# Gate's first-layer rows moved into the FIR stage, and the store of the triangular inverses split in two

**Profiler page.** The page is one execution under the profiler, slowest core; times in us unless marked ns, Lnnn a source line. Parts: engine busy times, 40 slices in busy tenths (PEclk is TensorE's granted clock), DMA queues, the critical chain, the costliest instruction groups (busy, mean ns, idle before and its releaser), DMA issues. The chain is left out here.

```text
span 1965.4 us, 46097 instructions
## 1 busy us (share of the span) xinstructions
PE 1382.1 (70%) x17598; PEld 1004.8 (51%) x17598; DVE 1393.2 (71%) x3157; ACT 1016.3 (52%) x1945; POOL 485.3 (25%) x373
## 2 busy tenths in 40 slices
PE   3688887888028516999999999999998972004950
PEld 2354455555028505766677666676766552003840
DVE  3688888888099932467777777777777756996146
ACT  0567666676013200256777777777778850003740
POOL 0244455445200000002111111111112210005776
PEclk8898888988568755599999999999998955556985
DMA  7344434443996571665555556555534110602776
GB/s 112 102 153 139 142 131 161 161 140 127 163 221 149 147 186 38 163 160 131 144 143 147 146 147 146 147 147 147 147 99 116 51 57 11 214 0 74 193 212 208
DMA packets 459097, 266.55 MB, mean 136 GB/s; under 512 B 237825, under 2 KB 441729, under 8 KB 458369
## 3 DMA queue, kind: packets, MB, share of 16 engines
q1 hardware_dynamic: 425040, 226.62, 43.3%
q0 software_dynamic: 6288, 20.98, 4.0%
q10 hardware_dynamic: 27552, 16.00, 3.7%
HBM read 151.07 MB, written 112.43 MB: 134 GB/s over the span
## 5 line engine op out<-in xcount | busy, mean ns | idle before, releaser
L1060 POOL TENSOR_TENSOR pr<-br,wk 128x1024 f32<-128x1024 f32 x64 | 135.7, 2120 | 761.5 <-DVE two L1311 597.6
L450 DVE SCALAR_TENSOR_TENSOR acc<-proj,cw,acc 128x512 f32<-128x512 f32 x288 | 271.1, 942 | 58.7 <-ACT acc L414 50.7
L517 PE MATMUL pP<-hT,wqkv 128*128 128x512 f32 x384 | 216.8, 694 | 65.1 <-ACT acc L414 50.5
L1859 ACT ACTIVATE hgT<-pT,scT 128x128 f32<-128x128 f32 x128 | 51.3, 453 | 185.6 <-PE pT L1839 185.6
L804 PE MATMUL pf<-vwin,band 128*96 128x88 f32 x512 | 79.3, 334 | 91.7 <-DMA band<-taps_d 91.7
L517 PEld LDWEIGHTS pP<-hT,wqkv 128*128 128x128 f32 x384 | 74.5, 215 | 131.3 <-issue 56.6
L1477 PE MATMUL pM<-bT,w1b 128*128 128x512 f32 x256 | 135.6, 657 | 0.0
L1160 DVE SCALAR_TENSOR_TENSOR xx<-pU,nrk,kv 128x128 f32<-128x128 f32 x256 | 77.4, 344 | 79.7 <-PE pU L1368 75.3
L804 PEld LDWEIGHTS pf<-vwin,band 128*96 128x96 f32 x512 | 78.4, 198 | 92.5 <-issue 48.6
L1368 PEld LDWEIGHTS pU<-state,kq 64*64 64x64 f32 x2048 | 85.0, 148 | 51.7 <-issue 48.5
L1095 ACT ACTIVATE bT<-pX 128x512 f32<-128x512 f32 x128 | 76.4, 597 | 64.7 <-PE pX L1435 64.5
(11 more groups left out here) (252 smaller groups left out, 3626.6 us busy)
## 6 DMA issues: line engine op xcount, KB each, us to landing
qkv_d<-tm SPq DMA_DIRECT2D x48, 512.0 KB, 3.0
qk_d<-sil SPq DMA_DIRECT2D x32, 512.0 KB, 3.7
kv<-qkv_d SPq DMA_DIRECT2D x128, 128.0 KB
br<-qkv_d SPq DMA_DIRECT2D x128, 128.0 KB, 3.0
xw<-in_x SPq DMA_DIRECT2D x16, 512.0 KB, 4.9
hT_d<-hT SPq DMA_DIRECT2D x16, 512.0 KB, 4.3
band<-taps_d SPq DMA_DIRECT2D x128, 64.0 KB, 2.1
qT<-qk_d SPq DMA_DIRECT2D x64, 128.0 KB
```

The costliest lines, as they stand in the source:

```text
L450: dve.scalar_tensor_tensor(acc[:, m % 2, :], proj[:, m, at:at + WIN], cw[:, m, tap:tap + 1], acc[:, m % 2, :], ALU.mult, ALU.add).then_inc ...
L517: i = pe.matmul(pP[:, m % 2, :], wqkv[:, k, m // 2, (m % 2) * P:(m % 2 + 1) * P], hT[:, t % 2, k, :], start=(k == 0), stop=(k == KT - 1))
L1060: pool.tensor_tensor(pr[:, :, :, :, :].rearrange("p k h n d -> p (k h n) d"), groups(t), wk[:, t // GT % 2, t % GT, :, :, :].rearrange("p ...
```

**Timings so far.**

- median of 3 runs: 1975.97 us (1974.67 to 1981.94)
- profiled execution, its own time: 1967.17 us
- span of the profiled execution: 1965.4 us
- mean granted TensorE clock over the span: 0.809 of full speed
- TensorE matmul busy: 1382.1 us (70%)
- VectorE busy: 1393.2 us (71%)
- ScalarE busy: 1016.3 us (52%)
- GpSimd busy: 485.3 us (25%)
- granted clock, 760 to 800 us: 0.50
- granted clock, 800 to 840 us: 0.67
- granted clock, 840 to 900 us: 0.91

**Task.**

```python
# delta rule, per batch, head and chunk of 32 tokens
A = -tril(kb @ k^T, -1);  T = solve_triangular(I - A, I, lower=True)   # the inverses
u, w = T @ v, T @ kb
for each chunk in order:                      # S is the state
    u_i = u_i - w_i @ S
    o_i = q_i @ S + tril(q_i @ k_i^T) @ u_i
    S   = S + k_i^T @ u_i
# four branches of every token: short FIR, long FIR (31 taps), delta_o, v
branches = [_fir(v, fir_s), _fir(v, fir_l), delta_o, v]
# the gate, per token and head
stats(p)  = [mean(p), sqrt(max(mean(p*p), 1e-8)), max(p)], each broadcast over 64 columns
head_in   = concat([hidden] + [stats(p) for p in branches] + branches, -1)
hmid      = gelu(head_in @ gW1 + gb1);  logits = hmid @ gW2 + gb2
w         = softmax(logits / clip(temp)), floored and normalised
o         = sum_i w_i * branches_i;  RMS norm over 64;  @ Wo
```

**Modification.** The first-layer rows (`w1b`, `wst`) are now built in `long_fir_and_inverses`: ScalarE's queue loads the rows of gW1, TensorE multiplies them ahead of group 8 of the FIR, and VectorE adds and copies the result at step 8 of the inversion. The inverses live in a tile that outlasts the stage and are stored in two parts: units of the first two groups (512 KB) from ScalarE's queue, the rest from GpSimd's. The stage no longer waits for them; the loads of inverses in the fused stage do, the first group on the first part, the third group on the second, and the tiles that reuse the memory on the second. Loads of inverses come after the group's other operands and have a semaphore of their own. The remaining set-up runs on VectorE at step 4 and TensorE waits for it at step 6. Tiles of the fused stage are carved from the memory of the FIR windows and the inverses.

```diff
+def load_chunk_operands(K, engine, g, landing):
+    qT, kT, kv = chunk_operands(K)
+    s = g % NSLOT
+    for b in range(B):
+        tok = slice(b * L + g * GC * CH, b * L + (g + 1) * GC * CH)
+        for n, x in enumerate((qT, kT)):
+            src = K.qk_d[n].rearrange("k (x d) t -> d (k x) t", d=D)[:, :, tok]
+            engine.dma_start(x[b // 2 * D:(b // 2 + 1) * D, s, b % 2, :, :], src).then_inc(landing.sem, 16)
+        for n in range(2):
+            engine.dma_start(kv[b * CH:(b + 1) * CH, s, n, :, :],
+                             K.qkv_d[1 + n, tok, :].rearrange("(c i) f -> i c f", i=CH)).then_inc(landing.sem, 16)
...
 def long_fir_and_inverses(K):
...
+        vwin = carve(K.win[:, :], 0, (B, WPB, C))
+        tinv = K.tinv
+        w1m = K.sb(st, "w1m", [P, 2, P])
+        w1s = K.sb(st, "w1s", [D, NBR, 2, P])
+        p1m = K.ps(st, "p1m", [P, 2, P])
+        p1s = K.ps(st, "p1s", [P, H, P])
...
+        def store_inverses(engine, landing, first, last):
+            units = K.tinv_d.rearrange("u j h i -> (u j h i)").rearrange("(p x) -> p x", p=P)
+            engine.wait_ge(s_f.sem, s_f.at(0))
+            for b in range(B):
+                r = slice(b * P // B + first, b * P // B + last)
+                engine.dma_start(units[r, :], flat[r, :]).then_inc(landing.sem, 16)
...
# on_sp, at the end of the stage
-            sp.wait_ge(s_to.sem, s_to.at(0))
             sp.wait_ge(s_fo.sem, s_fo.at(0))
...
# on_act, ahead of the evictions: 13 loads of gW1's rows; behind them:
+            store_inverses(act, K.s_t0, 0, NSLOT * GC // 2)
...
# on_dve, inside the inversion
             for j in range(CH - 1):
+                if j == CH // 4:
+                    dve.wait_ge(s_m.sem, s_m.at(0))
+                    dve.tensor_tensor(K.w1b[:, :, :], K.w1b[:, :, :], p1m[:, :, :], ALU.add).then_inc(s_ma.sem, 1)
+                    dve.tensor_copy(K.wst[:, :, :], p1s[:, :, :]).then_inc(s_ma.sem, 1)
...
# on_pe
+            def first_layer():
+                pe.wait_ge(s_half.sem, s_half.at(0))
+                pe.wait_ge(s_w1.sem, s_w1.at(0))
+                for k in range(2):
+                    pe.matmul(p1m[:, k, :], half[:, :], w1m[:, k, :], start=True, stop=True)
+                for h in range(H):
+                    for n in range(NBR):
+                        for s in range(2):
+                            c = 2 * NG - 1 - (s * NG + (n // 2) * 2 * H + h * 2 + n % 2)
+                            i = pe.matmul(p1s[:, h, :], pick[:, c:c + P], w1s[:, n, s, :], start=(n + s == 0),
+                                          stop=(n == NBR - 1 and s == 1))
+                i.then_inc(s_m.sem, 1)
...
             for g in range(NG8):
+                if g == 2 * NB:
+                    first_layer()
...
# on_pool
-            pool.wait_ge(s_f.sem, s_f.at(0))
-            pool.dma_start(K.tinv_d.rearrange("u j h i -> (u j h i)").rearrange("(p x) -> p x", p=P), flat).then_inc(s_to.sem, 16)
+            store_inverses(pool, K.s_t1, NSLOT * GC // 2, P // B)
...
 def delta_gate_mix(K):
...
# on_sp, chunks_in
+                load_chunk_operands(K, sp, g, s_in[s])
+                if g == 0:
+                    sp.wait_ge(K.s_t0.sem, K.s_t0.at(0))
+                if g == NS:
+                    sp.wait_ge(K.s_t1.sem, K.s_t1.at(0))
                 for b in range(B):
                     units = K.tinv_d[b * T + g * GC:b * T + (g + 1) * GC].rearrange("c j h i -> j c (h i)")
-                    sp.dma_start(mp[block(b), s, :, :, :].rearrange("p c h i -> p c (h i)"), units).then_inc(s_in[s].sem, 16)
...
+                    sp.dma_start(mp[block(b), s, :, :, :].rearrange("p c h i -> p c (h i)"), units).then_inc(s_mp[s].sem, 16)
...
# on_sp, behind the first two groups: the 13 loads of gW1's rows are gone, 10 loads of other parameters stay
# on_dve
-                if s == 2:
+                if s == GC:
                     constants()
# constants() on VectorE: the memsets, the addition to w1b and the copies to wst are gone
# on_pe
-                if s == 2:
-                    constants()
+                if s == BEHIND:
+                    pe.wait_ge(s_w.sem, s_w.at(0))
+                    pe.wait_ge(s_tw0.sem, s_tw0.at(0))
```

More of the change, by code:

```diff
@@ L1 @@
+import math
 from contextlib import ExitStack
@@ L31 @@
 SEG = L // NSEG
+NG = H * NBR
+GC, NSLOT = 4, 2
+NEW = P - CH
+WPB = -(-L // NEW)
 EPS_LN, EPS_L2, EPS_RMS = 1e-5, 1e-6, 1e-5
@@ L134, in row, with carve, chunk_operands @@
         return self.rows[:, n, t // TPB, :]
+def carve(flat, at, shape):
+    n = math.prod(shape)
+    names = [f"d{i}" for i in range(len(shape))]
+    return flat[:, at:at + n].rearrange(f"p ({' '.join(names)}) -> p {' '.join(names)}", **dict(zip(names, shape)))
+def chunk_operands(K):
+    win = K.win[:, :]
+    n = NSLOT * 2 * H * GC * CH
+    return (carve(win, 0, (NSLOT, 2, H, GC * CH)), carve(win, n, (NSLOT, 2, H, GC * CH)),
+            carve(win, 2 * n, (NSLOT, 2, GC, C)))
+def load_chunk_operands(K, engine, g, landing):
[9 more added lines that the diff above has]
+                             K.qkv_d[1 + n, tok, :].rearrange("(c i) f -> i c f", i=CH)).then_inc(landing.sem, 16)
 def modulation(K):
@@ L628, in long_fir_and_inverses @@
 def long_fir_and_inverses(K):
-    pe, dve, act, pool, sp = K.pe, K.dve, K.act, K.pool, K.sp
+    pe, dve, act, pool, sp, a = K.pe, K.dve, K.act, K.pool, K.sp, K.a
     with ExitStack() as st:
@@ L633, in long_fir_and_inverses @@
         NG8, NQ = C // G, P // CH
-        NEW = P - CH
-        WPB = -(-L // NEW)
         COLS = NEW + STRIP
@@ L638, in long_fir_and_inverses @@
         NS = UNITS * H // P
-        vwin = K.sb(st, "vwin", [P, B, WPB, C])
+        vwin = carve(K.win[:, :], 0, (B, WPB, C))
         band = K.sb(st, "band", [P, NB, G, COLS])
         amat = K.sb(st, "amat", [P, NS, CH, CH])
-        tinv = K.sb(st, "tinv", [P, 2, CH, H, CH])
+        tinv = K.tinv
+        w1m = K.sb(st, "w1m", [P, 2, P])
+        w1s = K.sb(st, "w1s", [D, NBR, 2, P])
+        half = K.sb(st, "half", [P, P])
+        pick = K.sb(st, "pick", [D, P + 2 * NG - 1])
         prod = K.sb(st, "prod", [P, NS * CH * CH // 4])
@@ L657, in long_fir_and_inverses @@
         s_q, s_qe, s_qs, s_nr = p.dma(1, B), p.sig(), p.sig(), p.sig(1, 2)
-        s_tn, s_f, s_fo, s_to = p.sig(), p.sig(1, 2 * (CH - 1)), p.dma(1, 4 * B), p.pool_dma()
+        s_tn, s_f, s_fo = p.sig(), p.sig(1, 2 * (CH - 1)), p.dma(1, 4 * B)
+        s_w1, s_c, s_half, s_m, s_ma = p.dma(1, 1 + 3 * NBR), p.sig(1, 2), p.sig(1, 2 + 4), p.sig(), p.sig(1, 2)
         def after(e, s, t, n=0):
@@ L719, in on_act @@
             act.activation(coef[:, :, :], coef[:, :, :], ACT.Sqrt).then_inc(s_sq.sem, 1)
+            act.dma_start(w1m[0:D, 0, :], a["gW1"][C:C + D, :]).then_inc(s_w1.sem, 16)
+            for n in range(NBR):
+                r = C + 3 * D * n
+                if n:
+                    act.dma_start(w1m[(n % 2) * D:(n % 2 + 1) * D, n // 2, :], a["gW1"][r:r + D, :]).then_inc(s_w1.sem, 16)
+                for s in range(2):
+                    act.dma_start(w1s[:, n, s, :], a["gW1"][r + (s + 1) * D:r + (s + 2) * D, :]).then_inc(s_w1.sem, 16)
+            act.dma_start(K.w1b[:, :, :], a["gW1"][C + 3 * NBR * D:, :].rearrange("(k p) n -> p k n", p=P)).then_inc(s_w1.sem, 16)
             for g in range(NG8):
@@ L729, in on_act @@
                                    ACT.Copy).then_inc(s_ev.sem, 1)
+            store_inverses(act, K.s_t0, 0, NSLOT * GC // 2)
         def on_dve():
             raw5 = flat.rearrange("p (u i h j) -> p u h i j", u=2, i=CH, h=H)
+            dve.memset(half[:, :], 0.0).then_inc(s_c.sem, 1)
+            dve.memset(pick[:, :], 0.0).then_inc(s_c.sem, 1)
+            dve.wait_ge(s_c.sem, s_c.at(0))
+            for n in range(2):
+                dve.memset(half[n * D:(n + 1) * D, n * D:(n + 1) * D], 1.0 / D).then_inc(s_half.sem, 1)
+            for n in range(4):
+                c = (n + 1) * 2 * NG - 1
+                dve.memset(pick[:, c:c + 1], 1.0).then_inc(s_half.sem, 1)
             dve.wait_ge(s_a.sem, s_a.at(0))
@@ L823, in long_fir_and_inverses @@
         p.close()
-NG = H * NBR
 def delta_gate_mix(K):
     pe, dve, act, pool, sp, a = K.pe, K.dve, K.act, K.pool, K.sp, K.a
-    T, NP, GC, NS = CPB, H // 2, 4, 2
+    T, NP, NS = CPB, H // 2, NSLOT
     GROUPS = T // GC
@@ L842, in delta_gate_mix @@
     with ExitStack() as st:
-        qT = K.sb(st, "qT", [P, NS, 2, H, GC * CH])
-        kT = K.sb(st, "kT", [P, NS, 2, H, GC * CH])
+        win, was = K.win[:, :], K.tinv[:, :, :, :, :].rearrange("p u j h i -> p (u j h i)")
+        qT, kT, kv = chunk_operands(K)
+        br = carve(win, 8192, (RB, 2, H, 2, D))
+        do = carve(win, 17408, (2, GC, 2, C))
+        hid, hm = carve(was, 0, (2, B, P)), carve(was, 1024, (2, H, P))
+        bT5 = carve(was, 2048, (RT, 2, H, P))
+        h2, x2, h2T = carve(was, 5120, (4, C)), carve(was, 6144, (5, C)), carve(was, 7424, (2, KT, P))
+        w1b, wst = K.w1b, K.wst
```

(33 more changed lines are left out.)

**After the run.** The edit cost 0.93% of the run time.

| | before | after |
|---|---|---|
| median, the two kernels in turn on one chip (4 runs each) | 1975.32 us (1966.59 to 1981.94) | 1994.99 us (1993.33 to 1996.12) |
| ratio after to before, 95% interval | | 1.0093 (1.0052 to 1.0135) |
| span of the profiled execution | 1965.4 us | 1993.4 us |
| mean granted TensorE clock | 0.809 | 0.807 |
| VectorE busy | 1393.2 us | 1391.4 us |

The change made the kernel slower by 0.9%. The profiled execution of before was a quick one, so the two spans differ by more (28.0 us) than the medians (19.7 us).

A forecast was written before the change was run, and what follows sets the result against it. A chain of waits at the FIR-to-fused seam, then a steady stage bound by TensorE. 6 + 30 - 4 - 1 = 31 us, perhaps 3 more from the clock: 1942 us, between 1929 and 1955, 0.93 for faster.

The forecast's parts named there:

- The moved product costs nothing, TensorE is idle there: FIR stage: moved matmuls cost some 17.7 us at half clock, but TensorE idles 10.83 of 40 us there, so nothing.
- The wait for the store becomes about 3 us of issuing: Seam between FIR and fused stage: 11.9 us store wait becomes about 3 us; about 6 us gained (3 to 10).
- gave half back for this sharing: Seam: loads already fill the DMA engines and now run beside the large store, so half the gain was taken off.
- The stop for the set-up vanishes, 30 us: Fused stage, after two chunks: TensorE's stop from 743.9 to 773.8 us, for parameters and first-layer rows, vanishes: 30 us gained.
- 4 us for the set-up left on VectorE: Fused stage, between chunks 3 and 4: VectorE's remaining set-up costs about 4 us, 2.49 us of it the row of wob.
- 1 us for the addition and the copy: Inside the inversion: adding and copying costs 1 us.
- 3 us from an earlier full clock: Fused stage: chunks following each other without a stop may find the full clock earlier, perhaps 3 us more, an estimate.
- The strongest way to the other side: TensorE, at half clock around the seam, stays there some 35 us longer in the dense steps; time 1976 us.

**Why the prediction was wrong.**

The prediction was 1942 us, from a sum of 31 us gained and 3 more from the clock; the kernel took 1994.99 us against 1975.32 before. The main cause is twofold. The multiplication of the gate's first-layer rows (the product), moved beside the FIR, made VectorE, which sets that stage's end, wait 22.86 us; and the stores that the stage no longer waited for still held the barrier behind it, for 35.3 us where the old store had held it for 11.9. With the product moved ahead of the FIR's fifth group and one store from ScalarE's queue, the kernel took 1945.41 us, where the kernel before had 1979.95 in the same set of runs.

- **"The moved product costs nothing, TensorE is idle there": wrong.** TensorE was idle near there, 30.34 us, but ahead of the FIR's fifth group of eight channels (group 4), and the product was placed ahead of group 8. The prediction had read the idle time from a window of 40 us (540 to 580 us), which does not show where in TensorE's order it lies. Of the 128 matmuls that this window counts, the timeline of the kernel before shows 64 as groups 0 to 3 and the other 64 as small transposes; the idle time comes behind those. So the product ran at 608.23 us, behind groups 4 to 7, and VectorE stood from 593.44 us, when it reached step 8, to 616.30 us. With the product ahead of group 4 instead, that wait was gone and the time fell from 1994.99 to 1974.99 us (the kernel before had 1975.32 us beside the first, 1979.95 beside the second). TensorE itself lost nothing that counted: the product took 8.0 us there, at a granted clock of 1.00, and not the 17.7 us that the old set-up had taken at half clock. The engine that lost was not the one whose idle time had been looked at.
- **"The wait for the store becomes about 3 us of issuing": wrong.** Taking away the semaphore wait did not take away the wait, since the barrier of all engines at the end of the stage ended only when GpSimd's stores had landed. With one store of all inverses from GpSimd's queue the first load was issued 11.92 us behind it; with the same store from ScalarE's queue 0.78 us. Even that gained less than the 6 us forecast for this term: from the store to the first chunk it took 25.0 us, before 27.4, since the loads then shared the DMA engines with the store. The prediction gave half back for this sharing (half of 11.9 less 3 is 4.5 us gained and not 6); of the 11.1 us between these two stores at the first load, the first chunk kept 1.8.
- **The smaller stores were given no time of their own to land: wrong.** In the change each read 28 or 4 partitions of one block of 32. Four stores of whole blocks held the seam for 22.3 us, four stores over all partitions for 12.5 us, and the rates in the middle of the store were 233 GB/s with the blocks against 422 GB/s with a single store over all 128 partitions. The change had 35.3 us; the part from 22.3 to 35.3 is open between its 28 rows in each block and the four small stores beside them.
- **"The stop for the set-up vanishes, 30 us": right.** From the first chunk to the first branch transpose the changed kernel took 65.6 us, before 93.5: 27.9 us gained, with what is left of the set-up already taken off. (TensorE's idle time began at 743.09 us by its row, 756.08 less 12.99, and not at 743.9.)
- **"4 us for the set-up left on VectorE": over-sized.** The wait of TensorE that it caused was 1.2 us (chunk 4 took 8.1 us, chunk 5 took 6.9 us), since TensorE had work of its own for part of it.
- **"1 us for the addition and the copy": right**, 0.9 us (616.30 to 617.24).
- **"3 us from an earlier full clock": not seen.** The term had no row behind it. Chunks that follow each other without a stop ran at half clock (granted 0.50 from 800 to 840 us, 0.70 from 840 to 860 us). In both traces the granted clock was still 0.50 when the first branch transposes began (824.1 us before, 847.6 after) and rose right behind them, to 0.86 from 825 to 830 us before and 0.81 from 850 to 855 us after. The rest of the fused stage, with the Sinkhorn iteration behind it, took 856.2 us, before 851.2. The same stretch took 862.1, 849.3, 861.6 and 851.7 us in four variants of the changed kernel, so this difference is not put down to the change.
- **The strongest way to the other side** was named as TensorE staying at half clock. That was not what made the kernel slower: the longer FIR stage (+23.7 us) and the longer wait at the seam (+23.4) stand against the 27.9 us gained, which leaves 19.2 us lost, and the medians differ by 19.7.

The Trainium skill's page "SBUF — State Buffer", section "Door 1: The DMA port swizzle (why `[64,N]` ≈ `[32,N]`)", states that a range of 32 partitions reaches 8 of the 16 ports through which DMA reaches SBUF, and that a range of 64 from partition 0 reaches no more. The traces here agree roughly as to the half: 233 GB/s with blocks of 32 partitions against 422 GB/s with all 128.

The Trainium skill's page "DMA: Bandwidth & Descriptors", section "Rules for kernel authors", advises one transfer over 128 partitions in place of two over disjoint halves of the partitions. The change split its store into eight transfers over smaller parts, and the runs point the same way: with one store of all inverses, from the same queue as the larger part, the first load came 11.92 us behind the store and not 35.3.

**What to carry to other kernels.**

Work that moves into another engine's idle time has to be placed by its instruction order: find the idle stretch in that engine's timeline, and see that the consumer on the stage's critical engine asks for the result only behind it. A wait taken from a program is gone only if no barrier behind it waits for the same DMA; look at what the first instruction past the barrier follows. And a load that may start beside a store still shares the DMA engines with it, so of the 11.1 us by which the first load came sooner, 1.8 were left at the first chunk. A store that is split should keep all 128 partitions in each part where the data allow it; the time to landing of a part that covers fewer is not its share of the whole one's.

**What the runs showed of the hardware.**

- The barrier of all engines at the end of this stage ended with the landing of the DMAs that GpSimd had issued and did not wait for those of ScalarE: 11.92 us from the store's issue to the first instruction behind the barrier against 0.78 us, with the same 4 MB store.
- Four stores in one queue that each read one block of 32 partitions moved 233 GB/s, one over all 128 partitions 422 GB/s. In the changed kernel a packet of 32 KB from GpSimd's queue took 2.30 us (the queue's share of 16 engines, 17.9% of 90 us, over 112 packets), in the kernel before 1.23 us (10.9% of 90 us, over 128).
- Four stores of 128 KB over four partitions each took 8.95 us to be issued from ScalarE's queue, one of 4 MB over 128 partitions 0.34 us. The four were issued beside GpSimd's stores, the one alone, so the number of partitions is not shown to be the reason. Issuing slowed beside a store elsewhere too: while the single store from ScalarE's queue was under way, pairs of loads took 2.07 to 3.63 us to be issued from SyncE's queue, and 1.08 to 1.24 us behind it.
